# One-hots of token pairs interleaved by two, column codes of 32, and the gates' bank written token by token, in a windowed-attention and product-key-expert kernel

## The chip, the cores and the metric

The kernel runs on 8 cores of one Trainium2 chip, each core on a slice of the sequence (512 positions of each of two batches, 1,024 tokens), with no exchange between the cores: what a core needs of its neighbours' tokens (a halo of two positions, and the sums behind the batch norm) it computes itself. The metric is the time of the slowest core in microseconds (us). Of each core the profile shows TensorE (PE for its matmuls, PEld for its weight loads), VectorE (DVE), ScalarE (ACT), GpSimd (POOL) and SyncE (SP, which issues the DMAs). TensorE has a granted clock; 1.00 in the rows is its upper level, 2.4 GHz, and 0.50 would be 1.2 GHz.

## The reference, cut to what matters

```python
x = x + _L0_attn_ref(_layernorm(x, axis=-1), Wq, bq, Wk, bk, Wv, bv)       # window of 5 positions
x = x + _L0_ffn_ref(_layernorm(x, axis=-1), gamma, beta, w_q, keys_p, down, up)

# _L0_ffn_ref: NH = 8 heads, K = 8, NK = 64, 4096 of the 16384 rows can be named
xn = (x - mean) * rsqrt(var + EPS) * bn_gamma + bn_beta                     # over all tokens
q = (xn @ w_q.T).reshape(b, s, 2, NH, KD).transpose(2, 0, 1, 3, 4)
sim = jnp.einsum('pbnhd,hkpd->pbnhk', q, keys_p)
scores, idx = jax.lax.top_k(sim, K)
all_scores = scores[0][..., :, None] + scores[1][..., None, :]              # 64 pairs per head
all_idx = idx[0][..., :, None] * NK + idx[1][..., None, :]
sc, pk = jax.lax.top_k(all_scores, K)
indices = jnp.take_along_axis(all_idx, pk, axis=-1)                         # 64 experts per token
hmid = jnp.einsum('bnd,bnhkd->bnhk', inputs, down[indices])
hmid = jax.nn.sigmoid(sc) * jax.nn.gelu(hmid, approximate=False)
return jnp.einsum('bnhk,bnhkd->bnd', hmid, up[indices])
```

Each token picks 64 of 4,096 experts, each with a gate sigmoid(sc). An expert's number is a pair (first key, second key), 64 by 64.

## The kernel before

**Attention.** The first stage works through windows of 128 rows of both batches, 34 of them (5 own, the others only for the sums of the batch norm), and meanwhile the tables `down` and `up` are split into a rounded high part and a low rest, the low rests going through HBM. It ends at about 231 us.

**Experts, dense.** The kernel doesn't gather experts. It computes the hidden value of all 4,096 experts for every token and multiplies by a gate that is zero for the experts that the token has not picked. Tokens go in 4 groups of 256; within a group a loop of 16 steps (`for s_ in range(ST)`), each of which does three things on TensorE:
- `hidden(d)` (line 826): 12 matmuls of 128x256 in fp32r, 256 experts' `down` against 256 tokens, into one bank; ScalarE's gelu takes it to `grid`.
- `gates(q)` (line 839): the gates of 16 tokens, below.
- `add_up(r, s_)` (line 808): 12 matmuls of 128x256, the weighted hidden values against `up`.

These belong to different groups: in round `r` (from -2 to 3, called rounds below) `add_up` works on group r, `gates` on group r+1, `hidden` on group r+2 and the choice of experts (`best_keys` to `encode`, on VectorE, with `choice_scores`, 8 matmul records of 128x512, on TensorE) on group r+2 as well, 128 tokens of it in each half of 8 steps. So round -1 has no `add_up`, rounds 0 and 1 have all, round 2 has neither `hidden` nor choices, and round 3 is `add_up` alone. The order on each engine is written out by hand; semaphores with constant counts tie the engines.

**The gates.** For 16 tokens at a time (a batch q), a matrix of 128 x 32 gates per token is needed: the expert's row code (0 to 127) by column code (0 to 31). It is made as a product of one-hots. The 64 picks of a token lie on 64 partitions; a pair of tokens shares the 128 partitions, the even one on the lower, the odd one on the upper half. For the 8 pairs of a batch VectorE makes
- `rows_hot` (line 1334): pick's row code == 0..127, a tile of 128 codes x 8 pairs in fp16, the pairs innermost;
- `cols_hot` (line 1334): 64 column codes x 8 pairs. The even token's picks have the codes 0 to 31; on the upper half of the partitions the iota starts at -32, so that the odd token's picks fall into 32 to 63;
- `cols_gate` (line 1344): `cols_hot` times the gate, which is split into two fp16 parts, 2 x 64 x 8 elements.

Then `gates` does, for each pair j, two accumulating matmuls (the two parts): `rows_hot[:, :, j]` is loaded as the stationary operand (128 x 128) and `cols_gate[:, m, :, j]` moves (128 x 64). Both are read at a step of 8 elements (16 bytes), and the 64 results are written into a PSUM bank whose layout is [32 codes, 16 tokens], that is, two runs of 32 elements with 64 bytes from one element to the next (`by_token`). 16 matmuls and 16 weight loads make a batch; there are 64 batches, 1,024 matmuls. `weigh` (line 1364) multiplies the batch's block of `grid` by that bank on VectorE, both read straight through.

**Order on VectorE in a step:** `one_hots` of the batch after next (waits until `gates` has done with the buffer of two batches earlier: `wait(dve, gate_done, q - 1)`), `weigh` of the batch before, `first_parts` (`cols_gate`) of the batch after, and one piece of the choices. The one-hots and the bank are double-buffered.

**Around it:** `copy_codes` on ScalarE (lines 1030 to 1032) takes the codes and gates of 128 tokens out of a bank, `split_gates` on GpSimd (line 625) makes the second part of the gates, `split_weights` on GpSimd (line 617) makes the low rest of the weighted hidden values, one tensor_tensor of 128x512 per step of rounds 0 to 2.

## Time and profile before

| | us |
|---|---|
| median of 3 runs | 613.84 (612.28 to 640.39) |
| the profiled execution | 606.26 |
| its span, on the slowest core | 604.5 |
| spans of the eight cores | 600.1 to 604.5 |
| TensorE busy | 565.5 (94%) |
| TensorE weight loads busy | 529.2 (88%) |
| VectorE busy | 501.5 (83%) |
| ScalarE busy | 286.5 (47%) |
| GpSimd busy | 258.5 (43%) |

The span runs from the first to the last instruction; some 1.8 us of the execution lie around it. Ends of matmuls are modelled, so the busy share of PE says little by itself: from one matmul to the next it is the distance of their starts, or a batch's length divided by its count, that tells the rate. In the chain of waits each piece is what the end was waiting for at that moment.

### The profile page before, as it was taken

To read this page: it belongs to the slowest core of one execution; us is meant where nothing else is said; L and a number is where in the kernel's file an instruction comes from. 1 tells how busy PE (TensorE), PEld (TensorE's weight loads), DVE (VectorE), ACT (ScalarE), POOL (GpSimd) and SP (SyncE) were. 2 spreads that over 40 slices of the span, in tenths; PEclk is the share of its full clock that TensorE was granted. 3 is DMA by queue.
4 is the path that set the end of the run, shared out by engine and by line. 5 is a ranking of instruction groups with operands and counts; after the bars stand their busy time and mean duration, and the time that the engine had idled before them with its cause. 6 is when DMAs were issued, how large, how long until landed. Compare 5 with 4: busy or idle time off the path is not lost.

```text
span 604.5 us, 12639 instructions; the slowest of 8 cores (600.1 to 604.5 us)
## 1 busy us (share of the span) xinstructions
PE 565.5 (94%) x4216; PEld 529.2 (88%) x4216; DVE 501.5 (83%) x1958; ACT 286.5 (47%) x718; POOL 258.5 (43%) x213
## 2 busy tenths in 40 slices
PE   3999799999999987957999999999999999999997
PEld 3899698988998987846989989899899899999987
DVE  2689899999889997599999999978888778886543
ACT  2489799999889872435212223223232232121132
POOL 2307687887667771175002044413423423444300
PEclk9999999999999996998899999999999999999999
DMA  6024657555323201374232423332243233223253
GB/s 165 29 79 130 206 163 223 180 176 176 123 70 122 89 1 34 107 245 155 90 88 69 134 62 123 106 93 103 88 137 107 74 127 94 74 72 105 70 175 105
DMA packets 46672, 69.00 MB, mean 114 GB/s; under 512 B 5264, under 2 KB 21648, under 8 KB 46608
## 3 DMA queue, kind: packets, MB, share of 16 engines
q1 hardware_dynamic: 46064, 67.67, 36.1%
q10 hardware_dynamic: 544, 0.52, 0.4%
q8 instruction: 34, 0.56, 0.4%
q14 instruction: 30, 0.25, 0.1%
HBM read 56.64 MB, written 11.53 MB: 113 GB/s over the span
## 4 chain that ended last, share of the span: by engine, by line
PE 55%; DVE 32%; issue 4%; DMA 3%; SPq 2%; ACT 2%; DVEq 0%; POOL 0%
PE bank L839 15%; PE bank L808 15%; PE bank L826 10%; PE bank L778 3%; PE bank L715 3%; DVE flat L1120 3%; PE bank L700 2%; DVE bst L1135 2%; DVE flat L1164 2%; DVE cols_gate L1344 2%; DVE topi L1268 2%; DVE flat L1184 2%; PE bank L730 2%; DVE rows_hot L1334 2%; DVE ln_lo L1176 2%
## 5 line engine op out<-in xcount | busy, mean ns | idle before, releaser
L839 PE MATMUL bank<-cols_gate,rows_hot 128*128 128x64 f16 x1024 | 136.8, 303 | 5.4 <-DVE cols_gate L1344 5.4
L839 PEld LDWEIGHTS bank<-cols_gate,rows_hot 128*128 128x128 f16 x1024 | 120.1, 147 | 9.6 <-issue 3.9
L617 POOL TENSOR_TENSOR wgt_lo<-grid,wgt_hi 128x512 fp32r<-128x512 f32 x48 | 67.4, 1406 | 129.8 <-ACT wgt_hi L1000 129.8
L1000 ACT ACTIVATE wgt_hi<-grid 128x512 fp32r<-128x512 f32 x64 | 40.5, 633 | 134.1 <-PE bank L808 114.8
L980 ACT ACTIVATE grid<-bank 128x512 f32<-128x512 f32 x64 | 38.3, 601 | 95.3 <-PE bank L826 94.4
L826 PE MATMUL bank<-ln_hi,down_hi 128*128 128x256 f32 x256 | 79.0, 309 | 0.9 <-DMA down_lo<-down_lo_scratch 0.9
L1334 DVE TENSOR_TENSOR rows_hot<-iota_rows,codesT 128x1024 f16<-128x1024 f16 x64 | 52.1, 813 | 33.0 <-PE bank L839 30.9
L808 PE MATMUL bank<-up_hi,wgt_hi 128*128 128x256 f32 x256 | 77.5, 303 | 0.9 <-DVE xres L1325 0.9
L826 PE MATMUL bank<-ln_lo,down_hi 128*128 128x256 f32 x256 | 74.6, 291 | 0.0
L826 PE MATMUL bank<-ln_hi,down_lo 128*128 128x256 f32 x256 | 74.2, 290 | 0.0
L808 PE MATMUL bank<-up_lo,wgt_hi 128*128 128x256 f32 x256 | 72.0, 281 | 0.0
L808 PE MATMUL bank<-up_hi,wgt_lo 128*128 128x256 f32 x256 | 72.0, 281 | 0.0
L700 PE MATMUL bank<-ln_hi,wgt_lo 128*128 128x256 f32 x272 | 59.5, 303 | 3.4 <-DVE ln_lo L1176 2.5
L575 POOL TENSOR_TENSOR hot<-hot,flat 128x512 f32<-128x512 f32 x31 | 39.8, 1282 | 40.6 <-DVE flat L1164 40.6
L715 PE MATMUL bank<-wgt_hi,ln_hi 128*128 128x258 f32 x272 | 54.5, 297 | 0.9 <-DVE flat L1224 0.9
L826 PEld LDWEIGHTS bank<-ln_hi,down_hi 128*128 128x128 f32 x256 | 51.4, 201 | 3.1 <-DMA down_lo<-down_lo_scratch 1.9
L826 PEld LDWEIGHTS bank<-ln_lo,down_hi 128*128 128x128 f32 x256 | 51.3, 200 | 1.2 <-issue 1.2
L700 PEld LDWEIGHTS bank<-ln_hi,wgt_lo 128*128 128x128 f32 x272 | 45.0, 193 | 8.3 <-DVE ln_lo L1176 7.7
L808 PEld LDWEIGHTS bank<-up_hi,wgt_hi 128*128 128x128 f32 x256 | 49.2, 192 | 2.8 <-DVE wgt_lo L1353 2.5
L826 PEld LDWEIGHTS bank<-ln_hi,down_lo 128*128 128x128 f32 x256 | 51.2, 200 | 0.0
L1344 DVE TENSOR_TENSOR cols_gate<-cols_hot,gate_parts 128x1024 f16<-128x1024 f16 x64 | 50.9, 795 | 0.1
L808 PEld LDWEIGHTS bank<-up_lo,wgt_hi 128*128 128x128 f32 x256 | 48.6, 190 | 0.2 <-issue 0.2
(147 smaller groups left out, 1400.8 us busy)
## 6 DMA issues: line engine op xcount, KB each, us to landing
down_lo<-down_lo_scratch SPq DMA_DIRECT2D x64, 256.0 KB, 2.9
up_lo<-up_lo_scratch SPq DMA_DIRECT2D x64, 256.0 KB, 2.6
flat<-x_tiles SPq DMA_DIRECT2D x34, 256.0 KB, 3.2
grid<-down_t SPq DMA_DIRECT2D x16, 256.0 KB, 4.6
down_lo_scratch<-down_lo SPq DMA_DIRECT2D x16, 256.0 KB, 4.0
grid<-up_c SPq DMA_DIRECT2D x16, 256.0 KB, 4.7
up_lo_scratch<-up_lo SPq DMA_DIRECT2D x16, 256.0 KB, 2.6
flat<-w_query SPq DMA_DIRECT2D x4, 512.0 KB, 4.5
```

The source lines that it names most:

```text
L575: g.tensor_tensor(acc_mid[:, 0, :], acc_mid[:, 0, :], l2, ALU.add).then_inc(stats_added, 1)
L617: g.tensor_tensor(wgt_lo[s_ % 2][:, :, :].rearrange(tokens, b=ST), grid[d // ST % 2][:, :, s_, :, :].rearrange("p b c t -> p c b t"), wgt_ ...
L700: last = mm(ps_g[:, m, :], w, x_, start=(t_ == 0), stop=(t_ == len(terms) - 1))
L715: last = mm(ps_v[b], x_, w, start=(t_ == 0), stop=(t_ == len(terms) - 1))
L778: last = mm(ps_sim[m][:, :], lnbT[:, c, n % 2 * P:(n % 2 + 1) * P], fold[:, c, m * 512:(m + 1) * 512], start=(c == 0), stop=(c == HC - 1))
L808: last = mm(ps_y[:, u, :], w, t_, start=(s_ == 0 and m == 0), stop=(s_ == ST - 1 and m == len(terms) - 1))
L826: last = mm(ps_hid[s_ % 2][:, c * GT:(c + 1) * GT], w, x_, start=(m == 0), stop=(m == len(terms) - 1))
L839: last = mm(by_token[:, 2 * j:2 * j + 2, :], rows_hot[s_ % 2][:, :, j], cols_gate[s_ % 2][:, m, :, j], start=(m == 0), stop=(m == PARTS - 1))
L980: a(grid[d // ST % 2][:, :, d % ST, :, :].rearrange("p b c t -> p c b t"), ps_hid[d % 2][:, :].rearrange("p (c b t) -> p c b t", c=CS, b=S ...
L1000: a(wgt_hi[s_ % 2][:, :, :].rearrange(tokens, b=ST), grid[r % 2][:, :, s_, :, :].rearrange("p b c t -> p c b t"), ACT.Copy).then_inc(wgt_r ...
L1334: last = v.tensor_tensor(hits[s_ % 2][:, :, :], iota[:, :, :], codesT[u][:, a_, j:j + PS].unsqueeze(1).broadcast_to(iota.shape), ALU.is_equal)
L1344: v.tensor_tensor(cols_gate[s_ % 2][:, :, :, :], cols_hot[s_ % 2][:, :, :].unsqueeze(1).broadcast_to(shape), gate_parts[u][:, :, j:j + PS] ...
```

## The change: what it does, and the diff

The one-hots are laid out in four blocks of two pairs instead of one block of eight: element order [block, code, pair of the block], so that two pairs are innermost. `cols_hot` has 32 codes instead of 64 and doesn't tell the two tokens of a pair apart. That is now in the gates: `gateT` and `gate_parts` have a slot for each token of the pair, and on the half of the partitions that belongs to the other token they hold zero, written once at the start by four memsets on GpSimd. `cols_gate` is [part and token (4), block (4), code (32), pair (2)], 1,024 elements as before. A matmul reads its stationary operand at a step of two elements (4 bytes) and its moving one as two runs of 32 at that step, and writes 64 elements side by side: the bank's layout is [16 tokens, 32 codes]. `weigh` now reads the bank with the tokens innermost, 128 bytes from one element to the next. `split_gates` works on 128 elements instead of 64. The numbers of matmuls and weight loads and the sizes that each has stay. The order of instructions stays on TensorE, VectorE and ScalarE, but for one wait of ScalarE on `const_ready`.

```diff
-        iota_rows = sb("iota_rows", [P, P, PS], f16)
-        iota_cols = sb("iota_cols", [P, 2 * HK, PS], f16)
+        iota_rows = sb("iota_rows", [P, P, 2], f16)
+        iota_cols = sb("iota_cols", [P, HK, 2], f16)
...
-        gateT = [sb(f"gateT{i}", [P, P // 2]) for i in range(2)]
-        gate_parts = [sb(f"gate_parts{i}", [P, PARTS, P // 2], f16) for i in range(2)]
-
-        rows_hot = [sb(f"rows_hot{i}", [P, P, PS], f16) for i in range(2)]
-        cols_hot = [sb(f"cols_hot{i}", [P, 2 * HK, PS], f16) for i in range(2)]
-        cols_gate = [sb(f"cols_gate{i}", [P, PARTS, 2 * HK, PS], f16) for i in range(2)]
+        gateT = [sb(f"gateT{i}", [P, TS, 2, PS]) for i in range(2)]
+        gate_parts = [sb(f"gate_parts{i}", [P, TS, PARTS * 2, PS], f16) for i in range(2)]
+
+        rows_hot = [sb(f"rows_hot{i}", [P, PS // 2, P, 2], f16) for i in range(2)]
+        cols_hot = [sb(f"cols_hot{i}", [P, PS // 2, HK, 2], f16) for i in range(2)]
+        cols_gate = [sb(f"cols_gate{i}", [P, PARTS * 2, PS // 2, HK, 2], f16) for i in range(2)]
...
-                g.tensor_tensor(gate_parts[u][:, 1, :], gateT[u][:, :], gate_parts[u][:, 0, :],
+                g.tensor_tensor(gate_parts[u][:, :, 2:4, :], gateT[u][:, :, :, :], gate_parts[u][:, :, 0:2, :],
                                 ALU.subtract).then_inc(split_step, 1)
...
-                by_token = ps_gate[s_ % 2][:, :].rearrange("p (n t) -> p t n", n=HK)
                 for j in range(PS):
                     for m in range(PARTS):
-                        last = mm(by_token[:, 2 * j:2 * j + 2, :], rows_hot[s_ % 2][:, :, j],
-                                  cols_gate[s_ % 2][:, m, :, j], start=(m == 0), stop=(m == PARTS - 1))
+                        last = mm(ps_gate[s_ % 2][:, j * 2 * HK:(j + 1) * 2 * HK], rows_hot[s_ % 2][:, j // 2, :, j % 2],
+                                  cols_gate[s_ % 2][:, 2 * m:2 * m + 2, j // 2, :, j % 2], start=(m == 0), stop=(m == PARTS - 1))
...
-                    a(gateT[u][side, :], ps_ct[side, 2, h:P:2], ACT.Identity, bias=0.5 * GATE, scale=0.5 * GATE)
-                    last = a(gate_parts[u][side, 0, :], ps_ct[side, 2, h:P:2], ACT.Identity, bias=0.5 * GATE, scale=0.5 * GATE)
+                    gates_ = ps_ct[side, 2, h:P:2].rearrange("p (t j) -> p t j", t=TS)
+                    a(gateT[u][side, :, h, :], gates_, ACT.Identity, bias=0.5 * GATE, scale=0.5 * GATE)
+                    last = a(gate_parts[u][side, :, h, :], gates_, ACT.Identity, bias=0.5 * GATE, scale=0.5 * GATE)
...
                 for hits, iota, a_ in ((rows_hot, iota_rows, 0), (cols_hot, iota_cols, 1)):
-                    last = v.tensor_tensor(hits[s_ % 2][:, :, :], iota[:, :, :],
-                                           codesT[u][:, a_, j:j + PS].unsqueeze(1).broadcast_to(iota.shape), ALU.is_equal)
+                    shape = [P, PS // 2, iota.shape[1], 2]
+                    last = v.tensor_tensor(hits[s_ % 2][:, :, :, :], iota[:, :, :].unsqueeze(1).broadcast_to(shape),
+                                           codesT[u][:, a_, j:j + PS].rearrange("p (g b) -> p g b", b=2).unsqueeze(2).broadcast_to(shape),
+                                           ALU.is_equal)
...
-                shape = [P, PARTS, 2 * HK, PS]
-                v.tensor_tensor(cols_gate[s_ % 2][:, :, :, :], cols_hot[s_ % 2][:, :, :].unsqueeze(1).broadcast_to(shape),
-                                gate_parts[u][:, :, j:j + PS].unsqueeze(2).broadcast_to(shape),
+                shape = [P, PARTS * 2, PS // 2, HK, 2]
+                v.tensor_tensor(cols_gate[s_ % 2][:, :, :, :, :], cols_hot[s_ % 2][:, :, :, :].unsqueeze(1).broadcast_to(shape),
+                                gate_parts[u][:, s_ % TS, :, :].rearrange("p m (g b) -> p m g b", b=2).unsqueeze(3).broadcast_to(shape),
                                 ALU.mult).then_inc(first_ready, 1)
...
-                block_ = grid[g % 2][:, b, :, :, :].rearrange("p s c t -> p (s c t)")
-                v.tensor_tensor(block_, block_, ps_gate[b % 2][:, :],
+                block_ = grid[g % 2][:, b, :, :, :].rearrange("p s c t -> p (s c) t")
+                v.tensor_tensor(block_, block_, ps_gate[b % 2][:, :].rearrange("p (t n) -> p n t", n=HK),
                                 ALU.mult).then_inc(gated, 1)
```

The one place where instructions come and go is the set-up on GpSimd (names of tiles and their sizes, partitions x elements):

```order
 L537 IOTA iota 128x8
-L539 IOTA iota_rows 128x1024
-L541 IOTA iota_cols 64x512
-L544 IOTA iota_cols 64x512
+L539 IOTA iota_rows 128x256
+L542 MEMSET gateT 128x128
+L543 MEMSET gate_parts 128x256
+L542 MEMSET gateT 128x128
+L543 MEMSET gate_parts 128x256
+L544 IOTA iota_cols 128x64
```

Three iotas of 2,048 elements in all give way to two of 320 and four memsets.

## Rows read from the trace of the kernel before

**Rows 1.** The page's busy times, then its chain of waits by line.

```profile
PE 565.5 (94%) x4216; PEld 529.2 (88%) x4216; DVE 501.5 (83%) x1958; ACT 286.5 (47%) x718; POOL 258.5 (43%) x213
...
PE bank L839 15%; PE bank L808 15%; PE bank L826 10%; PE bank L778 3%; PE bank L715 3%; DVE flat L1120 3%; PE bank L700 2%; DVE bst L1135 2%; DVE flat L1164 2%; DVE cols_gate L1344 2%; DVE topi L1268 2%; DVE flat L1184 2%; PE bank L730 2%; DVE rows_hot L1334 2%; DVE ln_lo L1176 2%
```

**Rows 2.** Windows by half round: length, busy PE, PEld, DVE, ACT, POOL, clock, DMA, GB/s.

```profile
288.00:320.50 32.50, 31.36 (x227) 28.79 (x228) 31.21 (x115) 6.20 (x16) 2.61 (x3) 0.95 0.28 82
320.50:354.20 33.70, 32.67 (x249) 30.14 (x248) 32.90 (x114) 6.99 (x18) 4.00 (x4) 1.00 0.31 99
354.20:391.80 37.60, 37.60 (x295) 35.54 (x293) 36.80 (x113) 11.66 (x25) 16.92 (x12) 1.00 0.32 109
391.80:433.80 42.00, 42.00 (x334) 40.30 (x333) 36.15 (x115) 12.02 (x26) 14.00 (x11) 1.00 0.31 101
433.80:475.60 41.80, 41.80 (x330) 39.81 (x329) 34.30 (x114) 11.78 (x25) 14.34 (x12) 1.00 0.32 105
475.60:518.20 42.60, 42.60 (x343) 41.27 (x342) 33.42 (x114) 10.64 (x23) 14.13 (x11) 1.00 0.31 94
```

**Rows 3.** Chain of waits in order of time, within rounds 0 and 2: start, length, what.

```profile
425.35 1.43 PE bank L808 x12
426.78 1.43 PE bank L826 x12
428.21 1.99 PE bank L839 x16
...
431.62 3.43 PE bank L778 x8
...
565.56 1.42 PE bank L808 x12
566.98 1.98 PE bank L839 x16
```

**Rows 4.** By line, matmuls and weight loads: count, duration in ns (min/median/max).

```profile
L839 PEld LDWEIGHTS bank<-cols_gate,rows_hot x1024: 141/146/173, 285.8 to 571.9; 128*128 128x128 f16 x171
L839 PE MATMUL bank<-cols_gate,rows_hot x1024: 290/303/345, 285.9 to 572.1; 128*128 128x64 f16 x171
L664 PEld LDWEIGHTS bank<-flat x64: 188/192/192, 154.3 to 177.4; 128*128 128x128 f32 x64
L664 PE MATMUL bank<-flat x64: 221/275/275, 154.4 to 177.4; 128*128 128x64 f32 x64
L752 PE MATMUL bank<-flat x16: 168/250/250, 241.2 to 242.8; 128*128 128x1 f32 x16
```

**Rows 5.** Chain of waits, the 16 matmuls of `fold_keys`, of 64 columns each.

```profile
154.61 1.73 PE bank L664 x16
```

**Rows 6.** By line, VectorE: count, duration in ns (min/median/max), and waits.

```profile
L1334 DVE TENSOR_TENSOR rows_hot<-iota_rows,codesT x64: 669/693/1817, 283.9 to 565.6; 128x1024 f16<-128x1024 f16 x64
L1334 DVE TENSOR_TENSOR cols_hot<-iota_cols,codesT x64: 410/418/1522, 284.5 to 566.2; 128x512 f16<-128x512 f16 x64
L1344 DVE TENSOR_TENSOR cols_gate<-cols_hot,gate_parts x64: 677/684/1644, 285.0 to 567.1; 128x1024 f16<-128x1024 f16 x64
L1364 DVE TENSOR_TENSOR grid<-grid,bank x64: 672/680/689, 291.3 to 572.4; 128x512 f32<-128x512 f32 x64
L1298 DVE TENSOR_TENSOR hot<-pos,iota x8: 1209/1220/2320, 263.5 to 512.6; 128x1024 f32<-128x1024 uint32 x8
```

**Rows 7.** By line, ScalarE's reads of a bank in steps of two, and GpSimd's rests.

```profile
L1030 ACT ACTIVATE codesT<-bank x16: 271/272/273, 272.3 to 529.1; 64x128 f16<-64x128 f32 x16
L1031 ACT ACTIVATE gateT<-bank x16: 204/206/207, 272.5 to 529.3; 64x64 f32<-64x64 f32 x16
L617 POOL TENSOR_TENSOR wgt_lo<-grid,wgt_hi x48: 1281/1302/2119, 355.6 to 571.1; 128x512 fp32r<-128x512 f32 x48
L625 POOL TENSOR_TENSOR gate_parts<-gateT,gate_parts x8: 298/311/760, 279.8 to 535.4; 128x64 f16<-128x64 f32 x8
```

**Rows 8.** Timeline of GpSimd's set-up: start, length, what.

```profile
12.83 1.94 POOL L539 IOTA iota_rows<- 128x1024 f16 x1
```

More of the change, by code:

```diff
@@ L538, in _ @@
                    allow_small_or_imprecise_dtypes=True)
-            g.iota(iota_rows[:, :, :], [[1, P], [0, PS]], base=0, channel_multiplier=0,
+            g.iota(iota_rows[:, :, :], [[1, P], [0, 2]], base=0, channel_multiplier=0,
                    allow_small_or_imprecise_dtypes=True)
-            g.iota(iota_cols[0:P // 2, :, :], [[1, 2 * HK], [0, PS]], base=0, channel_multiplier=0,
-                   allow_small_or_imprecise_dtypes=True).then_inc(const_step, 1)
-            pool.wait_ge(const_step, 6)
-            g.iota(iota_cols[P // 2:P, :, :], [[1, 2 * HK], [0, PS]], base=-HK, channel_multiplier=0,
+            for u in range(2):
+                g.memset(gateT[u][:, :, :, :], 0.0)
+                g.memset(gate_parts[u][:, :, :, :], 0.0)
+            g.iota(iota_cols[:, :, :], [[1, HK], [0, 2]], base=0, channel_multiplier=0,
                    allow_small_or_imprecise_dtypes=True).then_inc(const_ready, 1)
@@ L1022, in copy_codes @@
             def copy_codes(n, u):
+                if n == 0:
+                    act.wait_ge(const_ready, 1)
                 wait(act, ct_done, n + 1)
```

## The prediction, made before the changed kernel was run

> **What bounds the kernel now.** I read the page's busy times first: PE 94%, VectorE 83% [rows 1]. Both are high, so the stages must be told apart. The page's chain has the gates' matmuls (L839) with 15% of the span, as much as `add_up` (L808) with its three times larger matmuls [rows 1]. The windows by half round [rows 2] then show two regimes. In round -1 (288 to 354 us) VectorE is busy 31.21 of 32.50 and 32.90 of 33.70 us: VectorE sets the pace. In rounds 0 and 1 (354.2 to 518.2 us, four halves of 37.60, 42.00, 41.80 and 42.60 us) PE has no gap, and VectorE is busy 36.80, 36.15, 34.30 and 33.42 us, so that it is nearly as full. The chain in order of time [rows 3] gives the price of a step there: `add_up` 1.43, `hidden` 1.43, `gates` 1.99 us, and once per half 3.43 us of choice scores. Eight steps are 8 x 4.85 + 3.43 = 42.2 us, which is the length of the later three halves. In round 2 the chain alternates 1.42 and 1.98 us, 3.40 us a step, over 13 steps up to 572 us.
>
> **The gates' matmuls.** One takes 1.99 / 16 = 124 ns in the chain, for 64 columns. Is that the weight load or the matmul? The shortest records, those of matmuls that found their weights ready, tell [rows 4]: 168 ns with one column (L752), 221 ns with 64 columns in fp32 (L664), 290 ns with the gates' 64 columns in fp16. Over the one column, 64 fp32 columns cost 53 ns and the gates' 64 cost 122 ns, all of the 124. Their load is not the slow part: its record is 146 ns (median), against 192 ns for the fp32 load of `fold_keys` [rows 4], whose pairs of load and matmul follow each other at 1.73 / 16 = 108 ns [rows 5], bound by that load since 53 ns of matmul are shorter. A load that is 46 ns shorter would allow 62 ns. So what takes 122 ns is either the moving read at 16 bytes a step or the write of a bank at 64 bytes a step, 1.9 ns an element. The loads, read at the same 16 bytes, don't suffer, hence I hold the bank's write for the cause. The change removes both: reads at 4 bytes, as L664 and the 128x256 matmuls have, and a bank written side by side.
>
> **Part by part.**
> - *Matmuls.* The new pace is the load's, 62 ns at most by the sum above, 54 ns if it is half of L664's 108; the other end is the 124 ns of now. I take 60 ns: a batch costs 0.96 us instead of 1.99, 1.03 us less. Over 64 batches that would be 66 us, but only where PE sets the pace.
> - *One-hots of the columns.* 256 elements instead of 512. `rows_hot` and `cols_hot` differ by 512 elements and by 693 - 418 = 275 ns [rows 6], 0.54 ns an element, so 256 fewer save 0.14 us a step on VectorE.
> - *Pairs innermost.* `rows_hot` and `cols_gate` keep 1,024 elements. They run at the rate of two a cycle now: 693 and 684 ns, against 1,220 ns for the 1,024 unpacked elements of L1298 [rows 6]. With two elements innermost a pair still lies in one word, so I take 0; the other end is +0.53 us for each of them.
> - *`weigh` reads the bank at 128 bytes a step.* No VectorE row has such a read. From below: nothing, now 680 ns [rows 6]. From above: the 1.9 ns an element at which PE writes the bank at a hop, in place of 1.05 (L1298 has 512 elements more than `weigh` and takes 540 ns more [rows 6]): 512 x 0.86 = +0.44 us. The nearest row is ScalarE's, which reads a bank in steps of two elements [rows 7]: 272 ns for 128 elements and 206 for 64, 1.03 ns an element. A bank gives an element from a new place in about 1.03 ns, and VectorE asks for one in 1.05. I take 0. The Trainium skill, in "Vector Engine (DVE) Microarchitecture Reference", section on measured stream behaviour, has a rule that speaks against the change: a port streams at full rate only in runs of two or more adjacent words, and one source that hops at every element took 1.73 ns a column instead of 1.054, which would make `weigh` some 0.35 us longer; it was measured in SBUF, and no row here has VectorE hop in a bank.
> - *Set-up and copies.* The iota of 1,024 elements took 1.94 us [rows 8]; four memsets are shorter than the iotas that go, and nothing of what they write is read before the masks of the first window. `split_gates` [rows 7] doubles to 128 elements, 0.3 us or less more, eight times in all, two steps before its result is used. ScalarE's copies keep their sizes. All 0: GpSimd's idle time hides it; without that cover `split_gates` would cost 2 us.
>
> **The sum, stage by stage.**
> - *Round -1:* VectorE-bound before and after. 16 steps x 0.14 = 2.2 us less. PE's gain is hidden.
> - *Rounds 0 and 1:* PE's half becomes 8 x (1.43 + 1.43 + 0.96) + 3.43 = 34.0 us. VectorE's becomes 36.80 - 1.1 = 35.7 at the worst, 35.2 - 1.1 = 34.1 in the mean of the four, plus the 0.8 us of short waits that even the full half of 37.60 shows. The pace passes to VectorE. Its busy time is not fixed: GpSimd's 1.3 us tensor_tensors [rows 7] hold up VectorE's two-input fp16 ones (maximum 1,817 ns for `rows_hot` against a median of 693 [rows 6]), and with less slack more of them meet. That is why the mean is not taken but 36.0 us, near the first half's 35.7 + 0.8. Four halves: 144 instead of 164.0 us, 20 us less; 34.2 to 36.5 us a half give 18 to 27.
> - *Round 2:* PE's step becomes 1.42 + 0.96 = 2.38 us. VectorE's four operations add up to 2.5 us by their medians [rows 6], 2.3 after the change, and a GpSimd operation that meets them adds up to 1.3. I take 2.7 a step: 13 x 0.7 = 9 us less (2.38 would give 13, 3.1 only 4).
> - Attention, the stall between rounds 1 and 2, and round 3: nothing.
>
> Together 2 + 20 + 9 = 31 us. Against the profiled execution of 606.26 us, span 604.5, that is 575; the three runs shown have a median of 613.84, 1.2% above it, and on their scale the **forecast is 583 us**, with 572 to 592 as its own range.
>
> **Rivals.**
> 1. *Matmuls only half cured* (say 92 ns, if a read at a 4-byte hop in fp16 still costs). Batch 1.47 us: PE's half 38.1 us, 0 + 4 + 4 + 4.5, round 2 at 2.9 a step 6.5, round -1 2: 21 us less, 593. Against it: fp32 columns at 4 bytes show nothing. Chance 0.10.
> 2. *`weigh` pays 0.44 us.* Round -1: 16 x (0.44 - 0.14) = +5. Rounds 0 and 1: VectorE's half 36 + 3.5 = 39.5 us, the first 1.9 longer, the others 2.3 to 3.1 shorter, -6. Round 2 at 3.1: -4. Together -5 us: 609, no change. For it: whatever slows PE's hopping write may also slow a hopping read; against it ScalarE's 1.03 ns. Chance 0.18.
> 3. *The matmuls don't change*, because the 122 ns come from something else, as fp16 itself: only VectorE's 2 us, 612. For it: no other fp16 matmul is in the trace to compare with. Chance 0.07.
> 4. *Slower: the pairs don't pack.* If VectorE needs more than two elements innermost to run two a cycle, `rows_hot` and `cols_gate` go to L1298's 1,220 ns, +1.06 us a step together, and `cols_hot` gains nothing. Round -1: +17. Rounds 0 and 1: a half of 36.8 + 8.5 = 45, 180 against 164, +16. Round 2: 3.5 and collisions, 3.8 against 3.40, +5. Together +38: 652. It decides against the change from about 0.55 us more of VectorE per step. The Trainium skill, "Vector Engine (DVE) Microarchitecture Reference", section on performance modes, says that even two elements per partition run packed; by that rule this rival falls, and no row here has so short a run. For packing: the source's word that repeats (`pos` in L1298, eight times) costs no rate. Chance 0.10.
>
> The forecast has the rest, 0.55. A price on top of it could come from PE's clock: round -1 leaves PE 2.4 us of work in 3.9. At 1.2 GHz that would be 4.8, and 16 us more; the windows show 1.00 and 0.95 there [rows 2]. It lies inside the range.
>
> **Numbers.** A measurement of this kernel tells about 2% (12 us) from no change. Faster by over 2% (below 601.6): the forecast, rival 1 and a little of rival 2, 0.68. Within 2%: rivals 2 and 3, 0.22. Slower: rival 4, 0.10. The range of 570 to 611 takes in the forecast, rival 1 and rival 2.
>
> **What would show it.** Gates' matmuls: the chain's pieces of L839 (then L838) of 0.96 instead of 1.99 us, and shortest records near 200 ns instead of 290. Packing: `rows_hot` near 693 and `cols_gate` near 684 ns, `cols_hot` near 0.28 us. `weigh` at 680 ns. The passing of the pace: VectorE busy 97% and more in the halves of rounds 0 and 1, waits on the gates' matmuls gone, and in their place PE waiting for `cols_gate` and `rows_hot`. Wrong would be a `weigh` above 0.9 us, one-hots above 1.1, or L838 pieces above 1.5 us.

## The result, and the profile after

| | before | changed |
|---|---|---|
| median, us | 614.32 (612.28 to 640.39, 4 runs) | 579.12 (577.75 to 590.95, 4 runs) |
| profiled execution, us | 606.26 | 580.05 |
| its span, us | 604.5 | 578.2 |

The ratio is 0.943 with a 95% interval of 0.937 to 0.950. A second set of runs of the same two kernels gave 580.91 against 606.22 us, 0.958 (0.955 to 0.960). The kernel before scatters more from set to set (606 to 615 us) than the changed one (579 to 581), so the two ratios stand 1.5% apart; either is a clear gain. The granted clock of TensorE goes with it: in an execution of before at 613.27 us two cores had a mean clock of 0.93 and spans of 611 us, the other six had 0.97 and more and 600.5 to 603.1 us. One run of the changed kernel, at 590.95 us, and the longest of before were in the chip's slower state and don't count in the ratios.

The page of the changed kernel answers [rows 1], busy times first, then the chain by engine and by line:

```profile
PE 487.8 (84%) x4216; PEld 446.4 (77%) x4216; DVE 511.4 (88%) x1958; ACT 286.0 (49%) x718; POOL 258.6 (45%) x216
...
DVE 65%; PE 19%; issue 7%; ACT 3%; DMA 3%; SPq 1%; POOL 1%; DVEq 1%; ACTq 0%
DVE rows_hot L1337 10%; DVE cols_gate L1348 9%; PE bank L808 5%; DVE cols_hot L1337 5%; DVE topi L1270 4%; DVE grid L1368 4%; DVE flat L1122 3%; PE bank L715 3%; DVE top L1264 2%; DVE bst L1137 2%; PE bank L700 2%; DVE besti L1292 2%; DVE flat L1166 2%; DVE flat L1186 2%; PE bank L826 2%
```

PE has lost 78 us of busy time. The gates' matmuls, 15% of the chain before, are no longer among its lines, and the one-hots have taken their place. VectorE has gained 10 us, though its largest edit was a saving: 64 x 0.134 = 8.6 us of `cols_hot` go. What comes instead are delays. Take what each record of VectorE lasts beyond the usual length of its kind (the shortest tenth of them), where that is over 0.25 us. These excesses add up to 12.8, 7.9 and 2.3 us in rounds 0, 1 and 2 of the kernel before and to 12.6, 14.5 and 13.6 us in the changed one (medians of the cores), 18 us more. e7 below shows what they are.

By line (count, duration in ns min/median/max), to be held against [rows 4, 6]:

```profile
L838 PEld LDWEIGHTS bank<-cols_gate,rows_hot x1024: 96/97/147, 284.1 to 545.7; 128*128 128x128 f16 x171
L838 PE MATMUL bank<-cols_gate,rows_hot x1024: 189/192/277, 284.2 to 545.7; 128*128 128x64 f16 x171
L1337 DVE TENSOR_TENSOR rows_hot<-iota_rows,codesT x64: 665/688/1814, 282.3 to 542.0; 128x1024 f16<-128x1024 f16 x64
L1337 DVE TENSOR_TENSOR cols_hot<-iota_cols,codesT x64: 275/284/1382, 282.9 to 543.7; 128x256 f16<-128x256 f16 x64
L1348 DVE TENSOR_TENSOR cols_gate<-cols_hot,gate_parts x64: 677/682/1685, 283.3 to 544.5; 128x1024 f16<-128x1024 f16 x64
L1368 DVE TENSOR_TENSOR grid<-grid,bank x64: 671/676/690, 289.3 to 545.9; 128x512 f32<-128x512 f32 x64
```

The matmul fell from 303 to 192 ns, and, which was not forecast, the weight load from 146 to 97. On VectorE the pairs pack (688 and 682 ns), `cols_hot` is 134 ns shorter, and `weigh` reads the bank at 128 bytes a step in 676 ns, no longer than before.

A batch on PE's timeline (start, length, what), to be held against the 1.99 us of [rows 3]:

```profile
459.13 0.66 PE L838 MATMUL bank<-cols_gate,rows_hot 128*128 128x64 f16 x16
```

(0.66 - 0.19) / 15 = 31 ns from one matmul to the next. As the median over all neighbours it is 29 ns on this core, and was 122 before.

The windows by round, of core 1 (length, busy PE, PEld, DVE, ACT, POOL, clock, DMA share, GB/s), answer [rows 2]; they run from the first `weigh` of a round to the next round's, and the last to the last `weigh`:

```profile
289.30:353.10 63.80, 47.35 (x464) 40.84 (x463) 61.85 (x226) 14.17 (x36) 8.42 (x8) 0.87 0.29 88
353.10:427.40 74.30, 66.26 (x675) 60.91 (x675) 72.70 (x227) 24.11 (x52) 30.43 (x24) 0.98 0.37 117
427.40:501.70 74.30, 59.84 (x643) 55.99 (x642) 72.70 (x226) 21.63 (x47) 28.78 (x23) 0.97 0.37 115
501.70:545.80 44.10, 30.66 (x391) 28.03 (x389) 43.85 (x60) 9.80 (x20) 20.31 (x15) 0.97 0.30 88
```

VectorE is busy 98% of rounds 0 and 1 and 99% of round 2. Where the time went, from the starts of the `weigh` records in the traces, as the median of the eight cores, in us:

| kernel | round -1 | round 0 | round 1 | round 2 |
|---|---|---|---|---|
| before | 66.1 | 83.8 | 81.7 | 49.5 |
| changed | 63.9 | 72.2 | 73.1 | 44.0 |
| changed, again (e9) | 63.9 | 73.6 | 74.2 | 44.2 |
| by code (e1) | 63.9 | 76.8 | 72.9 | 44.1 |
| by eight (e2) | 64.8 | 88.2 | 82.6 | 50.2 |
| by four (e3) | 63.9 | 73.3 | 69.5 | 44.0 |
| by one (e4) | 84.2 | 91.0 | 90.2 | 58.4 |
| rows by eight (e5) | 64.0 | 73.5 | 70.2 | 43.6 |
| columns by eight (e6) | 65.4 | 89.5 | 82.1 | 49.5 |
| low rests of round 2 (e7) | 63.9 | 74.2 | 73.7 | 38.9 |
| all low rests (e8) | 64.2 | 75.7 | 73.3 | 39.0 |
| four and round 2 (e10) | 63.9 | 73.3 | 69.0 | 39.2 |

Round 0 of e2 and of e6 is longer than before's because PE, which sets its pace there, was granted a lower clock on some cores of these two executions. At 0.81 it took 92.3 to 92.7 us in e2 and 89.5 to 89.7 in e6; on their cores at 1.00 it took 84.0 to 84.1 and 82.5 to 82.6, against before's 83.8. Before against changed the rounds are 2.2 + 11.6 + 8.6 + 5.5 = 28 us. On the two slowest cores it is 2.3 + 9.4 + 7.5 + 5.3 = 24.5, and 2.0 lie ahead of round -1, of the 26.3 us between the spans. Where round -1 starts (286 to 291 us) differs from core to core in both kernels as much as that; it is not the change's.

The changed kernel met the lower clock too, on cores 4 to 7, and it cost nothing there. Core 4 in round 0:

```profile
352.00:423.20 71.20, 71.20 (x646) 65.71 (x647) 68.27 (x228) 23.67 (x51) 29.05 (x23) 0.80 0.39 121
```

PE was busy all the time there, and the round took 71.2 to 72.0 us on these four cores, against 72.4 to 74.4 on cores 0 to 3.

### The profile page after: what moved, and what is told of

Read it like the earlier page. It is cut to its first block, busy times and chain, and to the rows that moved or that the text cites. A ratio compares the mean times of both kernels' runs of the same rounds, so it can differ in the third digit from the quotient of the medians.

```text
span 578.2 us, 12643 instructions; the slowest of 8 cores (572.0 to 578.2 us)
## 1 busy us (share of the span) xinstructions
PE 487.8 (84%) x4216; PEld 446.4 (77%) x4216; DVE 511.4 (88%) x1958; ACT 286.0 (49%) x718; POOL 258.6 (45%) x216
## 4 chain that ended last, share of the span: by engine, by line
DVE 65%; PE 19%; issue 7%; ACT 3%; DMA 3%; SPq 1%; POOL 1%; DVEq 1%; ACTq 0%
DVE rows_hot L1337 10%; DVE cols_gate L1348 9%; PE bank L808 5%; DVE cols_hot L1337 5%; DVE topi L1270 4%; DVE grid L1368 4%; DVE flat L1122 3%; PE bank L715 3%; DVE top L1264 2%; DVE bst L1137 2%; PE bank L700 2%; DVE besti L1292 2%; DVE flat L1166 2%; DVE flat L1186 2%; PE bank L826 2%
## 5 line engine op out<-in xcount | busy, mean ns | idle before, releaser
L838 PE MATMUL bank<-cols_gate,rows_hot 128*128 128x64 f16 x1024 | 43.5, 197 | 48.6 <-DVE cols_gate L1348 36.7
L826 PE MATMUL bank<-ln_hi,down_hi 128*128 128x256 f32 x256 | 81.6, 319 | 2.7 <-ACT grid L979 1.5
L838 PEld LDWEIGHTS bank<-cols_gate,rows_hot 128*128 128x128 f16 x1024 | 36.8, 100 | 57.7 <-issue 52.2
L826 PE MATMUL bank<-ln_lo,down_hi 128*128 128x256 f32 x256 | 76.7, 300 | 0.0
L826 PE MATMUL bank<-ln_hi,down_lo 128*128 128x256 f32 x256 | 76.5, 299 | 0.0
L1337 DVE TENSOR_TENSOR rows_hot<-iota_rows,codesT 128x1024 f16<-128x1024 f16 x64 | 65.1, 1017 | 2.7 <-DVE pos L1295 1.0
L826 PEld LDWEIGHTS bank<-ln_hi,down_hi 128*128 128x128 f32 x256 | 53.7, 210 | 5.0 <-issue 2.8
L1348 DVE TENSOR_TENSOR cols_gate<-cols_hot,gate_parts 128x1024 f16<-128x1024 f16 x64 | 56.2, 878 | 0.1
L826 PEld LDWEIGHTS bank<-ln_lo,down_hi 128*128 128x128 f32 x256 | 53.8, 210 | 1.2 <-issue 1.2
L826 PEld LDWEIGHTS bank<-ln_hi,down_lo 128*128 128x128 f32 x256 | 53.5, 209 | 0.0
L700 PEld LDWEIGHTS bank<-ln_hi,wgt_lo 128*128 128x128 f32 x272 | 44.8, 192 | 11.1 <-DVE ln_lo L1178 10.4
```

The costliest lines, as they stand in the source:

```text
L700: last = mm(ps_g[:, m, :], w, x_, start=(t_ == 0), stop=(t_ == len(terms) - 1))
L826: last = mm(ps_hid[s_ % 2][:, c * GT:(c + 1) * GT], w, x_, start=(m == 0), stop=(m == len(terms) - 1))
L838: last = mm(ps_gate[s_ % 2][:, j * 2 * HK:(j + 1) * 2 * HK], rows_hot[s_ % 2][:, j // 2, :, j % 2], cols_gate[s_ % 2][:, 2 * m:2 * m + 2, ...
L1337: last = v.tensor_tensor(hits[s_ % 2][:, :, :, :], iota[:, :, :].unsqueeze(1).broadcast_to(shape), codesT[u][:, a_, j:j + PS].rearrange("p ...
L1348: v.tensor_tensor(cols_gate[s_ % 2][:, :, :, :, :], cols_hot[s_ % 2][:, :, :, :].unsqueeze(1).broadcast_to(shape), gate_parts[u][:, s_ % T ...
```

## The experiments

Two things changed for PE at once: the step at which its operands are read (16 to 4 bytes), and the bank that it writes (64 bytes from element to element, then side by side). The prediction had named the bank. Theory A is that; theory B is the reads. e1 to e4 ran on one chip, e5 to e8 on a second, e9 and e10 on a third, each beside the kernel before (median 615.15, 605.98 and 606.22 us).

**e1, the bank in its old layout.** Pairs by two and the masked gates stay; `by_token` is defined as in the kernel before.

```diff
-                        last = mm(ps_gate[s_ % 2][:, j * 2 * HK:(j + 1) * 2 * HK], rows_hot[...]
+                        last = mm(by_token[:, 2 * j:2 * j + 2, :], rows_hot[...]
...
-                block_ = grid[g % 2][:, b, :, :, :].rearrange("p s c t -> p (s c) t")
-                v.tensor_tensor(block_, block_, ps_gate[b % 2][:, :].rearrange("p (t n) -> p n t", n=HK),
+                block_ = grid[g % 2][:, b, :, :, :].rearrange("p s c t -> p (s c t)")
+                v.tensor_tensor(block_, block_, ps_gate[b % 2][:, :],
```

> The changed kernel with the bank in its old layout: pairs interleaved by two and masked gates stay, but the matmuls write runs of 32 elements 64 bytes apart and weigh reads the bank straight through. Theory A (the prediction's: the hopping write of the bank is what made a gates matmul 122 ns longer than one of one column): shortest matmul record stays near 290 ns and a batch near 1.9 to 2.0 us, weight load near the changed kernel's 97 ns, rounds 0 and 1 bound by PE again, time 605 to 612. Theory B (the 16-byte step of the reads is the cause): matmul near 190 ns, batch near 0.5 us, time as the changed kernel, 577 to 582. weigh 0.68 us in both.

583.89 us, ratio 0.946 (0.935 to 0.957). By line, and a batch on the timeline:

```profile
L839 PEld LDWEIGHTS bank<-cols_gate,rows_hot x1024: 96/125/186, 292.6 to 552.0; 128*128 128x128 f16 x171
L839 PE MATMUL bank<-cols_gate,rows_hot x1024: 216/247/348, 292.7 to 552.1; 128*128 128x64 f16 x171
L1369 DVE TENSOR_TENSOR grid<-grid,bank x64: 670/676/689, 297.9 to 552.3; 128x512 f32<-128x512 f32 x64
...
459.65 1.06 PE L839 MATMUL bank<-cols_gate,rows_hot 128*128 128x64 f16 x16
```

Theory A falls. The hopping bank costs a matmul 27 ns (216 against 189), not 98, and the distance is (1.06 - 0.25) / 15 = 54 ns. The time is 2 us above theory B's range, and only round 0 is slower than in the changed kernel. On cores 4 to 7, at a clock of 0.81, it took 78.5 us. Core 4:

```profile
353.50:432.00 78.50, 78.50 (x658) 72.96 (x659) 70.88 (x228) 23.98 (x52) 29.84 (x23) 0.81 0.36 110
```

VectorE is busy 90% there, PE all the time: at the lower clock PE, slowed by the hops, sets the pace again, and the round is 7 us longer than the changed kernel's 71.2 at 0.80. At 1.00 (cores 0 to 3) it took 75.0 us, with VectorE 98% busy. The longest span, 584.9 us, is that of a core that reached round -1 late (first `weigh` at 297.9 us).

**e2, one-hots interleaved by eight, bank token by token.** A constant `IN = 8` takes the place of the 2 in the shapes, iotas and indices: `rows_hot[s_ % 2][:, j // IN, :, j % IN]`, and so on.

> The changed kernel with the one-hots interleaved by eight again: reads at a step of 16 bytes for stationary and moving operand, bank written token by token, 32 codes, masked gates. Theory A: shortest matmul record near 190 ns; the weight load keeps the 146 ns of before, so that the load sets the pace at about 60 ns a pair, batch near 0.96 us (the term that the prediction had), time 579 to 585 since VectorE sets the pace either way. Theory B: matmul near 290 ns, batch near 1.9 us, time 605 to 612.

620.88 us, ratio 1.009 (0.997 to 1.021). The gain is gone, as theory B has it, though the time is 9 us above its range; whether this kernel is a little slower than before, the interval leaves open. On the four cores whose round 0 ran at 1.00 the rounds take 64.2, 84.1, 81.6 and 49.8 us, within 0.3 of before's but for round -1, which is 1.9 shorter.

```profile
L839 PEld LDWEIGHTS bank<-cols_gate,rows_hot x1024: 142/146/171, 281.7 to 584.2; 128*128 128x128 f16 x171
L839 PE MATMUL bank<-cols_gate,rows_hot x1024: 291/302/342, 281.8 to 584.4; 128*128 128x64 f16 x171
...
505.92 1.99 PE bank L839 x16
```

The last line is from its chain of waits: 1.99 us a batch, as before [rows 3]. The bank written side by side gave nothing as long as the reads were slow; behind a read of 122 ns the hop of the bank is hidden. This run also has the 32 column codes and the masked gates, and `cols_hot` at 284 ns: what they save VectorE counts for nothing while PE sets the pace.

**e3, interleaved by four** (`IN = 4`).

> One-hots interleaved by four: reads at a step of 8 bytes. If the load's time goes with the step of the read in bytes, its record lies between 97 and 146 ns, near 110; if only a new place of 16 bytes at every element costs, it stays at 97. VectorE's one-hots unchanged at 0.68 us.

Two runs, 577.39 and 575.14 us.

```profile
L839 PEld LDWEIGHTS bank<-cols_gate,rows_hot x1024: 112/117/147, 284.3 to 540.9; 128*128 128x128 f16 x171
L839 PE MATMUL bank<-cols_gate,rows_hot x1024: 218/242/263, 284.4 to 541.0; 128*128 128x64 f16 x171
...
461.54 1.16 PE L839 MATMUL bank<-cols_gate,rows_hot 128*128 128x64 f16 x16
```

A step of 8 bytes lies between: a load record of 117 ns, and 61 ns from matmul to matmul. Both operands have it here, so that the run doesn't tell which of the two makes the 61.

**e4, no interleaving** (`IN = 1`).

> No interleaving: reads of the matmuls are side by side, and VectorE's innermost run of the codes is one element, repeated. The prediction's rival 4 priced this: rows_hot and cols_gate at about 1.2 us instead of 0.68, cols_hot 0.42, time about 650. If VectorE packs all the same, 579. The weight load: 97 ns or less.

One run, 654.0 us.

```profile
L839 PE MATMUL bank<-cols_gate,rows_hot x1024: 189/193/277, 285.4 to 617.2; 128*128 128x64 f16 x171
L1349 DVE TENSOR_TENSOR cols_gate<-cols_hot,gate_parts x64: 1208/1219/2251, 284.1 to 615.2; 128x1024 f16<-128x1024 f16 x64
L1338 DVE TENSOR_TENSOR rows_hot<-iota_rows,codesT x64: 1195/1216/2337, 282.4 to 613.1; 128x1024 f16<-128x1024 f16 x64
L1338 DVE TENSOR_TENSOR cols_hot<-iota_cols,codesT x64: 407/417/1515, 283.6 to 614.2; 128x256 f16<-128x256 f16 x64
```

That is the prediction's rival 4, brought about on purpose, at the prices that it named (1.22 us, 1.22 us, 0.42 us; forecast 652). For PE, 2 bytes a step are no better than 4. So two is the shortest run that keeps VectorE packed and already all that PE wants.

**e5 and e6, one operand each.** `rows_hot` (stationary) interleaved by eight with `cols_hot` and `cols_gate` (moving) by two, and the reverse: `IR, IC = 8, 2` and `2, 8`.

> rows_hot, the stationary operand, interleaved by eight (weight loads read at a step of 16 bytes), cols_hot and cols_gate by two (the moving operand at 4 bytes), bank token by token. Theory C (the moving read sets the matmul's time, the load only suffers beside it): shortest matmul 189 ns, and the distance from one matmul to the next that of the load alone, 55 to 62 ns, load record 146 ns. Theory D (a load at 16 bytes is itself the 122 ns): distance 110 to 122 ns, time 605 to 612. Under C 578 to 583, VectorE sets the pace.

> The reverse: stationary operand at a step of 4 bytes, moving operand at 16. Theory C: shortest matmul 290 ns, distance 122 ns, load record 97 ns, rounds 0 and 1 bound by PE, time 605 to 612. Theory D: distance 29 to 60 ns, time 578 to 583.

576.4 and 612.0 us, one run each. First e5, then e6:

```profile
L839 PEld LDWEIGHTS bank<-cols_gate,rows_hot x1024: 140/171/178, 284.5 to 542.1; 128*128 128x128 f16 x171
L839 PE MATMUL bank<-cols_gate,rows_hot x1024: 222/224/253, 284.6 to 542.1; 128*128 128x64 f16 x171
...
458.64 1.17 PE L839 MATMUL bank<-cols_gate,rows_hot 128*128 128x64 f16 x16
```

```profile
L839 PEld LDWEIGHTS bank<-cols_gate,rows_hot x1024: 96/118/147, 285.2 to 577.1; 128*128 128x128 f16 x171
L839 PE MATMUL bank<-cols_gate,rows_hot x1024: 275/296/321, 285.2 to 577.2; 128*128 128x64 f16 x171
...
456.47 2.03 PE L839 MATMUL bank<-cols_gate,rows_hot 128*128 128x64 f16 x16
```

Theory C holds, theory D falls, though C's sizes were off: in e5 the shortest matmul is 222 ns and not 189, the load record 171 and not 146, and the time 2 us below its range; in e6 they are 275 and not 290, 118 and not 97, with a distance of 117 and not 122. The moving operand at 16 bytes makes (2.03 - 0.30) / 15 = 115 ns by itself. The stationary one makes (1.17 - 0.22) / 15 = 63 ns, and its load record is long. All of the time gained hangs on the moving operand: with it at 16 bytes (e6) nothing is gained, with the stationary one at 16 (e5) all is. 64 columns at 16 bytes a step cost 1.8 ns each.

In one table, the distance from matmul to matmul, as the median over all pairs of neighbours on one core, in ns:

| step of stationary / moving, bytes | bank | distance | us |
|---|---|---|---|
| 16 / 16 (before) | 64-byte hops | 122 | 614.3 |
| 16 / 16 (e2) | side by side | 122 | 620.9 |
| 4 / 16 (e6) | side by side | 117 | 612.0 |
| 8 / 8 (e3) | side by side | 62 | 576.3 |
| 16 / 4 (e5) | side by side | 60 | 576.4 |
| 4 / 4 (e1) | 64-byte hops | 56 | 583.9 |
| 4 / 4 (changed) | side by side | 29 | 579.1 |
| 2 / 2 (e4) | side by side | 29 | 654.0 |

Below some 60 ns the time no longer follows, since VectorE sets the pace (at the lower clock e1's 56 ns were still too many). Differences of a few us between rows of different chips say nothing; e3's and e5's shorter times are taken up under e10.

**e7, the low rests of round 2 on VectorE.** Why did round 2 take 3.11 us a step and not 2.7? The changed kernel's timeline there (start, length, engine, what):

```profile
513.77 1.50 POOL L617 TENSOR_TENSOR wgt_lo<-grid,wgt_hi 128x512 fp32r<-128x512 f32 x1 [0.98 <-ACT wgt_hi L999]
514.05 1.76 DVE L1337 TENSOR_TENSOR rows_hot<-iota_rows,codesT 128x1024 f16<-128x1024 f16 x1
515.74 0.28 DVE L1337 TENSOR_TENSOR cols_hot<-iota_cols,codesT 128x256 f16<-128x256 f16 x1
515.94 0.67 DVE L1368 TENSOR_TENSOR grid<-grid,bank 128x512 f32<-128x512 f32 x1
```

`rows_hot`, 0.69 us by itself, lasts 1.76 beside a GpSimd tensor_tensor of 1.50. It ends at 515.81, 0.54 us after GpSimd's operation (515.27). Such a delay of 1.1 us comes once in nearly every one of the 15 steps, on `rows_hot` in 8 to 10 of them and on `cols_hot` in 2 to 4 (1.37 for 0.28 us). And the lag is always the same: over the eight cores, the 149 `rows_hot` that began beside a `wgt_lo` of GpSimd and ended after it did so by 0.55 us in the median (546 to 553 ns for the middle four fifths), the 50 `cols_hot` by 0.15 us. That is about what their 1,024 and 256 elements take at 0.54 ns each: VectorE seems to have got on with the operation only once GpSimd had ended. In round 2 of the kernel before, the same operation of GpSimd fell into VectorE's wait for PE, and `rows_hot` kept its length:

```profile
547.33 1.29 POOL L617 TENSOR_TENSOR wgt_lo<-grid,wgt_hi 128x512 fp32r<-128x512 f32 x1 [2.07 <-ACT wgt_hi L1000]
548.59 0.69 DVE L1334 TENSOR_TENSOR rows_hot<-iota_rows,codesT 128x1024 f16<-128x1024 f16 x1 [1.17 <-PE bank L839]
```

The edit, beside which PE's `add_up` waits for VectorE's rests in round 2:

```diff
-                    if is_group(r) and r != GROUPS - 1:
+                    if is_group(r) and r < LOW_FROM:          # LOW_FROM = 2
                         split_weights(ST * r + s_, s_)
...
-                    if r == GROUPS - 1:
+                    if is_group(r) and r >= LOW_FROM:
                         split_last(ST * r + s_, s_, r % 2)
```

> The changed kernel, but in round 2 the low rests (wgt_lo) are made by VectorE as in round 3, 0.60 us a step, instead of by GpSimd. Theory: in round 2 each GpSimd tensor_tensor holds up one of VectorE's two-input fp16 operations for about 1.1 us; without it VectorE's step is 2.0 + 0.6 = 2.6 instead of 3.11 us: 12 steps x 0.5 = 6 us less than the changed kernel, 573. Rival: GpSimd's operation costs nothing that VectorE would not wait for anyway (PE or ScalarE set the 3.11): then VectorE's 0.6 come on top or change nothing, 579 to 586.

574.72 us, ratio 0.947 (0.940 to 0.955). The same place:

```profile
514.17 0.68 DVE L1358 TENSOR_TENSOR wgt_lo<-grid,wgt_hi 128x512 fp32r<-128x512 f32 x1
514.78 0.68 DVE L1349 TENSOR_TENSOR cols_gate<-cols_hot,gate_parts 128x1024 f16<-128x1024 f16 x1
515.38 0.68 DVE L1338 TENSOR_TENSOR rows_hot<-iota_rows,codesT 128x1024 f16<-128x1024 f16 x1
515.98 0.28 DVE L1338 TENSOR_TENSOR cols_hot<-iota_cols,codesT 128x256 f16<-128x256 f16 x1
516.18 0.68 DVE L1369 TENSOR_TENSOR grid<-grid,bank 128x512 f32<-128x512 f32 x1
```

Five operations at their own lengths, 2.61 us from `wgt_lo` to `wgt_lo` (514.17 to 516.78), as computed. Round 2 is 5 us shorter (38.9 against 44.0), of the 6 that the theory had.

**e8, all low rests on VectorE** (`LOW_FROM = 0`; `gelu` then waits for `last_split`, and `group_low` comes ahead of `split_last`, since ScalarE's `group_scaled` waits for it).

> The low rests made by VectorE in rounds 0 to 2; GpSimd's share of VectorE's operands goes but for the choices' own. VectorE's half in rounds 0 and 1: 31.1 us as in round -1 plus 8 x 0.6 = 35.9 instead of 36.7 in the mean, 3 us less for four halves, and round 2 as above: 9 us less than the changed kernel, 570. Rival: VectorE now waits for ScalarE's wgt_hi in every step, or the collisions in rounds 0 and 1 cost less than 0.6 us a step: 575 to 585.

576.39 us, ratio 0.949 (0.941 to 0.957), which is the rival's range and not the 570 of the theory. Round 2 gained the same 5 us, but rounds 0 and 1 took 149.0 us, against 145.3 and 147.8 in the two traces of the changed kernel: nothing gained, and some 1 to 4 us lost. The VectorE lines of round 1 (busy us, mean ns), first of the changed kernel, then of e8:

```profile
L1348 DVE TENSOR_TENSOR cols_gate<-cols_hot,gate_parts 128x1024 f16<-128x1024 f16 x16 | 18.5, 1154 | 0.0
L1337 DVE TENSOR_TENSOR rows_hot<-iota_rows,codesT 128x1024 f16<-128x1024 f16 x16 | 15.9, 992 | 0.6 <-DVE pos L1295 0.3
```

```profile
L1338 DVE TENSOR_TENSOR rows_hot<-iota_rows,codesT 128x1024 f16<-128x1024 f16 x16 | 13.1, 820 | 0.6 <-DVE pos L1296 0.3
L1358 DVE TENSOR_TENSOR wgt_lo<-grid,wgt_hi 128x512 fp32r<-128x512 f32 x16 | 10.9, 684 | 0.7 <-ACT wgt_hi L1000 0.7
L1349 DVE TENSOR_TENSOR cols_gate<-cols_hot,gate_parts 128x1024 f16<-128x1024 f16 x16 | 10.9, 683 | 0.0
```

The collisions go (18.5 + 15.9 to 10.9 + 13.1 us, 10.4 less), and 10.9 us of `wgt_lo` come. In rounds 0 and 1 a GpSimd operation falls in part beside VectorE's searches and reads of banks, which it doesn't hold up (in the changed kernel 81 of the 384 `weigh` of rounds 0 to 2, over all cores, lie for more than half beside a `wgt_lo` and take 675 ns in the median, as the 260 that lie clear of one; for the `top` searches it is 210 against 208), and costs about what VectorE would need for the work; in round 2, without searches, it costs 1.1 us against 0.6.

**e9 and e10, the changed kernel again, and by four with e7's edit.**

> The changed kernel as it is, timed on the same chip as the next run: 577 to 580 us.

> The changed kernel with the one-hots interleaved by four and the low rests of round 2 on VectorE. Theory: TensorE has slack, so that 62 ns a pair instead of 29 costs nothing, and only the second edit counts: 4 us below the changed kernel. Rival: the step of four also shifts where GpSimd's operations meet VectorE's in rounds 0 and 1 (round 1 took 69.5 us with four against 73.1), then 6 to 8 us below, 571. Second rival: the two together make PE late in round 2: no gain.

580.91 us (0.958, 0.955 to 0.960), 1 us above what was expected, and 571.17 us (0.943, 0.940 to 0.947), on the same chip. e10 is the fastest kernel of this study, 9.7 us or 1.7% below the changed one. The theory's 4 us is missed; the rival had the cause, and its 6 to 8 us were too few. In the table, against e9, 5.0 us are round 2 and 5.2 are round 1, where `cols_gate` and `rows_hot` meet GpSimd less:

```profile
L1339 DVE TENSOR_TENSOR rows_hot<-iota_rows,codesT 128x1024 f16<-128x1024 f16 x16 | 13.5, 844 | 0.6 <-DVE pos L1297 0.3
L1350 DVE TENSOR_TENSOR cols_gate<-cols_hot,gate_parts 128x1024 f16<-128x1024 f16 x16 | 12.5, 781 | 0.0
```

By four and rows by eight (e3, e5) both have the shorter round 1, with 60 ns a matmul on PE. Counted as above, the delays of VectorE in round 1 are 15.9 us in e9, 10.9 in e3, 11.6 in e5 and 9.0 in e10, and the rounds are 74.2, 69.5, 70.2 and 69.0 us: the differences against e9 are 5.0, 4.3 and 6.9 us of delay, and 4.7, 4.0 and 5.2 us of time. That the delay depends on where GpSimd's operation starts within VectorE's step is shown inside e5, between the cores of one execution: in round 2 five cores took 43.5 to 44.4 us and three took 39.8 to 40.0. One of the three, core 1:

```profile
514.31 1.29 POOL L618 TENSOR_TENSOR wgt_lo<-grid,wgt_hi 128x512 fp32r<-128x512 f32 x1 [1.22 <-ACT wgt_hi L1000]
514.37 0.68 DVE L1369 TENSOR_TENSOR grid<-grid,bank 128x512 f32<-128x512 f32 x1
514.97 1.18 DVE L1349 TENSOR_TENSOR cols_gate<-cols_hot,gate_parts 128x1024 f16<-128x1024 f16 x1
```

GpSimd's operation starts with `weigh`, which isn't held up, and only its rest delays `cols_gate`, by 0.5 us instead of 1.1 (0.7 in the mean of its 11 delays in this round). Again the delayed operation ends 0.55 us after GpSimd's (516.15 and 515.60). What moved the start on these three cores, and why a slower PE moves it in round 1, was not tested.

## Why the prediction was right, and where it was not

The forecast was 583 us, within 572 to 592; measured 579.1. Of its terms:

- **The total: near, in part by luck.** The sum was 31 us. The rounds gave 28 and the spans of the two profiled executions lie 26.3 apart, yet the medians lie 35 apart, and in the second set 25.3. The forecast had set its 31 us against a median of 613.84, in which PE's clock has a part: e2, whose matmuls have before's pace, takes 8 us more for round 0 at 0.81 than at 1.00, and the changed kernel at 0.80 takes none more. The prediction had no term for this.
- **What bounds the kernel, stage by stage: right.** Rounds 0 and 1 and round 2 were PE's, round -1 VectorE's. The 66 us that the matmuls would have given by themselves became 28.
- **The cause of the 122 ns: wrong.** The prediction held the bank's write for it, from the loads, which were read at the same 16 bytes and seemed not to suffer. They did: with 4 bytes the load record is 97 ns and not 146, and the pair of load and matmul follows at 29 ns (e5 has the load alone at 16 bytes: 60). The comparison with the fp32 load of `fold_keys` could not show that, as it was not known what an undisturbed fp16 load takes. The moving read alone makes 117 of the 122 (e6), and the bank's hop, 27 by itself, is hidden behind it (e1, e2). That the time came out right all the same is because the change removed both; it says nothing for this step.
- **The pace of 60 ns: mis-sized.** 29 to 31. The bound of 62 that was worked out for a load at 16 bytes is what e5 measured, 60 to 63; the change took that away too. A batch costs 0.5 us instead of 0.96. It moved the time by nothing, since both lie below VectorE's step.
- **VectorE's operations: right.** Packed pairs, `cols_hot` 0.134 us less (0.14), `weigh` unchanged. Round -1 gained 2.2 us, as the sum had it. Rule and row on `weigh`: one source that hops at every element cost nothing from a bank at 128 bytes a step, 676 against 680 ns, so the rule of the Trainium skill ("Vector Engine (DVE) Microarchitecture Reference", section on measured stream behaviour), measured in SBUF, doesn't carry to a bank; had it, `weigh` would by an estimate from its figures have been 0.68 + 0.35 = 1.03 us. The two elements to a row pack, as the same page's section on performance modes has it, and one element to a row doesn't (e4).
- **Rounds 0 and 1: right.** 36.0 us a half was forecast; the median core has (72.2 + 73.1) / 4 = 36.3, and 20.2 us less than before against 20. In e9 it is 36.9. The reason given for not taking the mean, that with less slack more operations meet, is what the delays show: 20.7 us in the two rounds before, 27.1 after.
- **Round 2: mis-sized.** 9 us forecast, 5.5 measured. The step is 3.11 us and not 2.7: a GpSimd operation meets a `rows_hot` or `cols_hot` in nearly every step and costs 1.1 us, where the prediction had taken 0.4 us, against a maximum of 1.3. With PE out of the way the two engines fall into a fixed rhythm, and the maximum is the rule; taking GpSimd's operation out gave 2.61 (e7). Before, it fell into VectorE's waits for PE.
- **The clock.** Round -1 ran at 0.87 on core 1, with PE busy 47.35 of 63.80 us, and at 0.75 to 0.81 on cores 4 to 7, below the 0.95 and 1.00 of before, and cost nothing: the round took 63.8 to 63.9 us on every core, its 2.2 us gained. The 16 us that the prediction priced for 1.2 GHz did not come, and its own figures give (4.8 - 3.9) x 16 = 14.

Rivals 1 to 3 fell as stated for the changed kernel. Rival 4 is the kernel of e4, and its 652 lies within 2 us of the 654.0 measured; but by the spans it is 47.7 us above before (652.2 against 604.5) and not 38, with round 2 at 8.9 us more where 5 was priced, so that this closeness owes something to the same high median.

## What to carry to other kernels

When several steps of a layout are changed at once, a matching total proves none of them; interleave the layouts one operand at a time before writing down which one cost the time. A one-hot that VectorE makes in fp16 for TensorE is interleaved by two at the least: the shortest run that VectorE still packed here, and a step at which TensorE read as fast as without any. But a faster TensorE is worth nothing where VectorE sets the pace; here the kernel by four, with the slower matmuls, was the fastest (e10). Once PE is fast and VectorE sets the pace, count GpSimd's two-input operations as VectorE's time: in a stage like round 2, where three of VectorE's four operations read two SBUF operands and no searches lie between, work of 0.6 us on VectorE was cheaper than 1.3 us on GpSimd.

## What the runs showed of the hardware that was not expected

- A matmul of 64 fp16 columns and its load of 128x128 follow each other at 29 ns. With the moving operand at a step of 16 bytes it is 117 ns; with both operands at 8 bytes it is 62, and which of them sets that was not separated.
- The load of 128 fp16 columns allows 60 ns at a step of 16 bytes, and 29 or less at 4.
- A matmul that writes a bank in 64-byte hops takes 27 ns more for 64 columns (e1), and nothing more where the reads already take 122 ns (e2); VectorE's read of a bank in 128-byte hops costs nothing (676 ns in the changed kernel, 676 straight through in e1).
- A GpSimd tensor_tensor of 1.3 us that starts just before VectorE's fp16 operation of two SBUF inputs holds it up by 1.1 us, and by less where it started earlier: the delayed operation of 1,024 elements ends 0.55 us after GpSimd's, whenever it began, one of 256 elements 0.15 us after. Beside `weigh`, which has one input in a bank, it costs nothing: 81 records of the changed kernel lie beside one, and none of all its `weigh` lasts over 690 ns.
- PE's clock of 0.80 in round 0 cost the changed kernel nothing; at 0.81 it cost some 8 us with the matmuls at 122 ns (e2), and 7 us more than the changed kernel with the hopping bank (e1).
